# Two attention layers over 16 sequences on one core: first steps, stack transfers, ring of banks and item orders changed

### Which function is being tuned?

```python
def layer0(x, enc):                       # 16 heads of 8
    xn = rmsnorm(x, norm_w)
    q = heads(xn @ Wq); k, v = heads(enc @ Wkv)
    q_phi, k_phi = taylor(q @ Wqf), taylor(k @ Wkf)      # [1, x, quadratic]
    linear = (q_phi @ (k_phi.T @ v)) / (q_phi @ sum(k_phi) + 1e-6)
    k_win, v_win = heads(xn @ Wwin)
    window = softmax(where(j <= i and j >= i - 64, q @ k_win.T / sqrt(8), min)) @ v_win
    return x + concat(linear, window) @ Wout

def layer1(x, enc, mask):                 # 16 heads of 64
    q, k, v = rope(heads(x @ Wq)), rope(heads(enc @ Wk)), heads(enc @ Wv)
    out = softmax(where(mask, q @ k.T / 8, -1e9)) @ v
    return layernorm(x + out @ Wo) * gamma + beta
```

### Which lines change?

The single order is replaced by orders for steps 0, 1, 2, 3, 16, 17 and 18 and one each for the other even and odd steps. The ring numbers only the items that a step really has. Weights are all issued after step 0's items, in four groups. The setup of the linear keys' weights moves into `A.enc` of the first sequence, and the clearing of the stacks moves to VectorE after step 1. The stack's writes go from twelve transfers to six, with the three or two slots of one part in one transfer, for which `Wq` and `Wwin` are given with their columns ordered by dimension; its reads go from ten to eight. In the last step VectorE does both products and the sum of the query's rotation, of which GpSimd did two.

```diff
-ORDER = [(x.split(":")[0], int(x.split(":")[1])) for x in """
-    A.xT:0 B.s0:0 C.q0:0 B.d0:0 C.q1:0 A.qk:0 A.rest:0 A.enc:0 B.lin0:0 B.s1:0 B.lin1:0 B.s2:0 B.d1:0 A.mid:0
...
-    C.fin:0 C.y:1 B.cT:1 K.kT:1 B.op:1 B.xT:0 P.v3:1 B.xT:1 K.vo:1 C.fin:1
-""".split()]
+ORDERS = {
+    0: items("""
+        L.load:0 L.norm:0"""),
+    1: items("""
+        A.xT:0 L.load:0 A.enc:0 A.qk:0 A.rest:0 A.w0:0 A.emid:0 A.mid:0 A.w1:0 A.elo:0 A.load:0 A.vw:0 A.lo:0
+        A.w2:0 A.rd:0 L.norm:0"""),
+    2: items("""
+        A.xT:0 A.qk:0 A.enc:0 P.v0:1 A.vw:0 A.emid:0 A.rest:0 A.elo:0 B.s0:0 B.s1:0 B.d0:0 P.v1:1 A.mid:0
...
+    "even": items("""
+        A.xT:0 B.s0:0 B.d0:0 C.q0:0 B.s1:0 C.q1:0 A.enc:0 A.vw:0 B.d1:0 B.s2:0 B.s3:0 B.d2:0 A.emid:0
...
+    "odd": items("""
+        A.xT:0 B.s0:0 C.q0:0 B.d0:0 C.q1:0 A.qk:0 B.s1:0 A.rest:0 B.d1:0 B.lin0:0 B.lin1:0 B.lin2:0 A.vw:0
...
@@ class Step @@
-        n = RING.index((name, j))
-        bank = n % NRING
-        mine = sum(1 for m in range(bank, n + 1, NRING) if stage_of(self, RING[m][0]) is not None)
-        return bank, self.filled[bank] + mine
+        n = self.place[name, j]
+        return n % NRING, n // NRING + 1
@@ sync @@
+            def copies(dst, src, n):
+                wide = src.rearrange("p (a c) -> p a c", a=1).broadcast_to([128, dst.shape[0], n])
+                return sp.dma_start(dst.rearrange("i d h c -> (d h) i c")[:, :, 0:n], wide)
...
-                        for i in range(SLOTS):
-                            if Q_PARTS[i] == part:
-                                sp.dma_start(img[0][i].rearrange("d h c -> h d c")[:, :, 0:T], tile[:, 0:T]).then_inc(a_out[p], 16)
+                        copies(img[0][Q_SLOTS[part]], tile[:, 0:T], T).then_inc(a_out[p], 16)
...
-                            for k in range(NJ):
-                                block_at = W * (NJ * e + k)
-                                sp.dma_start(qst[p][r, :, k, e, :], qi[:, :, block_at:block_at + W]).then_inc(a_st[p], 16)
+                            of_k = qi[:, :, T * e // 2:T * e // 2 + T // 2].rearrange("r h (k t) -> r h k t", k=NJ)
+                            sp.dma_start(qst[p][r, :, :, e, :], of_k).then_inc(a_st[p], 16)
...
-            run_steps(sp, emit, {0: load_more, 1: load_last})
+            run_steps(sp, emit, {0: load_weights})
@@ vector @@
-            v.memset(qst[0][:, :, :, :, :], 0.0).then_inc(stacks_cleared, 1)
...
+            def split_values(st):
+                v.tensor_copy(ident_b[:, :], ident[:, :])
+                v.tensor_copy(window[:, :, 0, :], window_f[:, :, :]).then_inc(consts, 1)
+                clear(0)
                 for n in range(4):
                     dve.wait_ge(prep_ev, 6 + n)
                     v.tensor_tensor(out=wvo_r[:, 1, n, :].bitcast(F32R), in0=ring[:, 2 + n, :], in1=wvo_r[:, 0, n, :],
                                     op=ALU.subtract).then_inc(w_rest, 1)
+                clear(1)
...
                         v.tensor_tensor(out=qT[:, 2 * n:2 * n + 2, :], in0=r.rearrange("d (k t) -> d k t", t=T), in1=cos,
                                         op=ALU.mult).then_inc(ring_drained[bank], 1)
+                        if st.b is None:
+                            part = qs[:, n % 2, :].rearrange("d (k t) -> d k t", t=T)
+                            sin = sinT[:, :].rearrange("d (a t) -> d a t", a=1).broadcast_to([128, 2, T])
+                            v.tensor_tensor(out=part, in0=part, in1=sin, op=ALU.mult).then_inc(c_qp, 1)
...
+                            v.tensor_tensor(out=qT[:, 2 * n:2 * n + 2, :], in0=qT[:, 2 * n:2 * n + 2, :], in1=part, op=ALU.add).then_inc(c_qr, 1)
@@ gpsimd @@
-            def clear_odd(filled):
-                g.memset(qst[1][:, :, :, :, :], 0.0).then_inc(stacks_cleared, 1)
...
-                    if name in ("C.q0", "C.q1", "C.q2", "C.q3"):
+                    if name in ("C.q0", "C.q1", "C.q2", "C.q3") and st.b is not None:
```

More of the change, by code:

```diff
@@ L51 @@
 KS = 112
-Q_PARTS = (0, 0, 1, 1, 0, 2)
-K_PARTS = (0, 1, 0, 1, 2, 0)
+Q_SLOTS = (slice(0, 3), slice(3, 5), slice(5, 6))
+K_SLOTS = (slice(1, 6, 2), slice(0, 5, 4), slice(2, 3))
 BIG = 8e9
 NVO = 32
+CLEARED = (9, 17)
 class Batch:
@@ L62, in __init__, with first @@
         self.h, self.p = half, parity
+    @property
+    def first(self):
+        return self.h == 0 and self.p == 0
     def of(self, array):
@@ L99 @@
 NRING = 8
-RING = [x for x in ORDER if x[0] in (
+RINGED = (
     "A.xT", "A.qk", "A.vw", "A.enc", "P.k0", "P.k1", "P.v0", "P.v1", "P.v2", "P.v3", "K.kT", "B.s0", "B.s1", "B.s2", "B.s3",
     "B.lin0", "B.lin1", "B.lin2", "B.lin3", "B.t0", "B.t1", "B.t2", "B.t3", "B.pv", "B.lpv", "B.o", "B.cT", "B.op", "B.xT",
[1 row of a table removed]
[1 row of a table added]
 def stage_of(step, name):
@@ L114, with __init__, filled @@
 class Step:
-    def __init__(self, stages, filled, last=None):
+    def __init__(self, number, stages, last=None):
         self.l, self.a, self.b, self.c = stages
-        self.filled, self.last = filled, last
-    def ring(self, name, j):
-        n = RING.index((name, j))
-        bank = n % NRING
-        mine = sum(1 for m in range(bank, n + 1, NRING) if stage_of(self, RING[m][0]) is not None)
-        return bank, self.filled[bank] + mine
[L128 to L133, removed]
+        self.number, self.last = number, last
+        self.items = ORDERS.get(number, ORDERS["odd" if number % 2 else "even"])
+        self.items = [x for x in self.items if stage_of(self, x[0]) is not None]
+        ringed = [x for x in self.items if x[0] in RINGED]
+        self.start = last.end if last is not None else 0
+        self.end = self.start + len(ringed)
+        self.place = {x: self.start + n for n, x in enumerate(ringed)}
+    def ring(self, name, j):
+        n = self.place[name, j]
+        return n % NRING, n // NRING + 1
+    def filled(self, bank):
+        return (self.end - bank + NRING - 1) // NRING
 STAGES = 4
 def run_steps(eng, emit, after=None):
-    filled, step = [0] * NRING, None
+    step = None
     for s in range(NB + STAGES - 1):
         stages = [Batch((s - n) // 2, (s - n) % 2) if 0 <= s - n < NB else None for n in range(STAGES)]
-        step = Step(stages, filled, step)
+        step = Step(s, stages, step)
         emit(step)
-        filled = [x + y for x, y in zip(filled, step.fills())]
         if after and s in after:
-            after[s](filled)
+            after[s](step)
 def drained(eng, sems, step, name, j, own=None):
@@ L287, in build @@
         ring = pb("ring", [128, NRING, 512])
-        loaded = [sem(f"loaded{n}") for n in range(3)]
+        loaded = [sem(f"loaded{n}") for n in range(4)]
         cleared, stacks_cleared, consts = sem("cleared"), sem("stacks_cleared"), sem("consts")
@@ L317, in build @@
         block = es.enter_context(nc.Block())
-        n_loaded = [0, 0, 0]
+        n_loaded = [0, 0, 0, 0]
         @block.sync
@@ L333, in _ @@
[L333 to L342, removed]
@@ L344, in load_last, with load_weights @@
-            def load_last(filled):
-                sp.wait_ge(stacks_cleared, 8)
-                load(2, qs[:, :, :], w1k.rearrange("c (a n) -> c a n", a=2))
-                for p in range(2):
[L348 to L355, removed]
+            def load_weights(st):
+                load(0, wq_s[:, :], wq)
+                load(0, nw_s[:, :], norm_w.rearrange("(p a) -> p a", a=1))
+                load(0, wwin_s[:, :], wwin)
+                load(1, qfT[:, 0, :], wqf)
+                load(1, kfT[:, 0, :], wkf)
+                load(1, blocks[:, :], tab_blocks)
+                load(1, wkv_s[:, :], wkv)
+                load(1, window_f[:, :, :], tab_window)
+                load(1, eps_col[:, :], tab_eps)
+                load(2, ka[:, :, :], w1v.rearrange("c (a n) -> c a n", a=2))
+                load(2, kb[:, :, :].rearrange("p a (k n) -> p (a k) n", n=D), w1o.rearrange("(k p) n -> p k n", p=128))
+                load(2, wout_s[:, :, :], wout.rearrange("(k p) n -> p k n", p=128))
+                load(2, big3[:, :], tab_big)
+                load(3, qs[:, :, :], w1k.rearrange("c (a n) -> c a n", a=2))
+                load(3, qT[:, 0:4, :].rearrange("c k t -> c (k t)"), w1q)
+                for p in range(2):
+                    load(3, cosk[S * p:S * p + S, :], tab_rope[0])
+                    load(3, sink[S * p:S * p + S, :], tab_rope[1])
+                load(3, cosT[:, :], tab_rope_t[0])
+                load(3, sinT[:, :], tab_rope_t[1])
+                load(3, sel[:, :], tab_sel)
+                load(3, gamma_s[:, :], gamma.rearrange("(a n) -> a n", a=1).broadcast_to([128, D]))
+                load(3, beta_s[:, :], beta.rearrange("(a n) -> a n", a=1).broadcast_to([128, D]))
@@ L357, in emit @@
             def emit(st):
-                for name, j in ORDER:
+                for name, j in st.items:
                     b = stage_of(st, name)
-                    if b is None:
-                        continue
                     p = b.p
```

(72 more changed lines are left out.)

116 lines of the change are left out of this document (71 added, 45 removed), and 2 rows, old and new, of tables (RING, RINGED).

### Where does the old version spend its time?

How to read it: one execution, slowest core, us unless ns; L and a number is a source line. 1 busy time by engine, 2 the same in 40 slices (tenths; PEclk the granted TensorE clock), 3 DMA queues, 4 the chain that set the end, 5 groups by cost and what they waited for, 6 DMA issues and landing times.

```text
span 645.3 us, 17066 instructions
## 1 busy us (share of the span) xinstructions
PE 554.2 (86%) x6333; PEld 482.9 (75%) x6333; DVE 537.8 (83%) x1236; ACT 371.1 (58%) x761; POOL 325.2 (50%) x349
## 2 busy tenths in 40 slices
PE   1452998999899989999899989998999989998845
PEld 0341877879787879788787878797988878777744
DVE  6625889898989897999989888989899898978643
ACT  1120685766667575757576665757575756656521
POOL 5303054646546473646464653656373646456363
PEclk9999999999999999999999989999999999999978
DMA  4194677473565447483758355474848374740100
GB/s 138 27 120 122 110 132 111 98 116 68 105 101 109 63 112 98 116 101 81 117 101 120 65 111 88 100 78 116 100 106 110 82 118 83 112 66 3 42 1 9
DMA packets 151127, 59.00 MB, mean 91 GB/s; under 512 B 83334, under 2 KB 148614, under 8 KB 151046
## 3 DMA queue, kind: packets, MB, share of 16 engines
q1 hardware_dynamic: 151046, 57.91, 51.9%
HBM read 33.23 MB, written 16.25 MB: 77 GB/s over the span
## 4 chain that ended last, share of the span: by engine, by line
PE 56%; DVE 13%; POOL 12%; issue 9%; ACT 4%; SPq 4%; DMA 1%; POOLq 0%; ACTq 0%; DVEq 0%
PE ring L637 9%; POOL qT L1003 7%; PE ring L622 7%; PE ring L560 5%; PE ring L569 5%; PE ring L629 5%; POOL qs L1000 4%; PE ring L596 3%; DVE mx L869 3%; PE ring L577 3%; ACT qs L748 2%; PE ring L436 2%; PE ring L620 2%; PE ring L542 2%; PE ring L438 2%
## 5 line engine op out<-in xcount | busy, mean ns | idle before, releaser
L1008 POOL TENSOR_TENSOR pex<-pex,rsum 128x512 f32<-128x512 f32 x64 | 66.1, 1042 | 115.4 <-DVE rsum L930 115.4
L1003 POOL TENSOR_TENSOR qT<-qT,qs 128x512 f32<-128x512 f32 x64 | 81.5, 1273 | 24.4 <-DVE qT L907 17.2
L748 ACT COPY qs<-ring 64x512 f32<-64x512 f32 x128 | 74.2, 580 | 31.7 <-PE ring L438 27.8
L1000 POOL TENSOR_TENSOR qs<-qs,sinT 128x512 f32<-128x512 f32 x64 | 81.7, 1276 | 20.6 <-ACT qs L748 20.6
L724 ACT ACTIVATE pt<-ring 128x512 f32<-128x512 f32 x128 | 75.0, 595 | 24.5 <-PE ring L560 23.8
L869 DVE TENSOR_REDUCE mx<-ring 128x4 f32<-128x512 f32 x128 | 86.0, 681 | 2.7 <-PE ring L545 2.1
L753 ACT ACTIVATE pex<-pex 128x512 f32<-128x512 f32 x64 | 40.4, 631 | 79.5 <-DVE pex L920 79.5
L876 DVE TENSOR_TENSOR pw<-ring,mx 128x512 f32<-128x512 f32 x128 | 85.1, 676 | 0.1
L560 PE MATMUL ring<-ident,pw 128*128 128x128 f32 x512 | 76.0, 276 | 0.9 <-DVE qT L907 0.2
L622 PEld LDWEIGHTS ring<-kbd,qT 128*128 128x128 f32 x512 | 69.8, 198 | 2.5
L622 PE MATMUL ring<-kbd,qT 128*128 128x128 f32 x512 | 70.0, 281 | 0.0
(11 more groups left out here) (161 smaller groups left out, 1349.0 us busy)
## 6 DMA issues: line engine op xcount, KB each, us to landing
vo<-vpair SPq DMA_DIRECT2D x32, 256.0 KB, 3.6
qst<-stack SPq DMA_DIRECT2D x64, 96.0 KB, 4.8
kst<-stack SPq DMA_DIRECT2D x16, 384.0 KB, 7.3
qlin<-stack SPq DMA_DIRECT2D x32, 192.0 KB, 6.1
kst<-stack SPq DMA_DIRECT2D x16, 288.0 KB, 5.2
stack<-hi SPq DMA_DIRECT2D x48, 80.0 KB, 2.1
stack<-hi SPq DMA_DIRECT2D x48, 64.0 KB, 2.1
stack<-mid SPq DMA_DIRECT2D x32, 80.0 KB, 2.2
```

Source lines behind the costliest of these rows:

```text
L748: last = cp(qs[64 * e:64 * e + 64, n % 2, :], r[64 - 64 * e:128 - 64 * e, :])
L1000: g.tensor_tensor(out=part, in0=part, in1=sin, op=ALU.mult).then_inc(c_qp, 1)
L1003: g.tensor_tensor(out=qT[:, 2 * n:2 * n + 2, :], in0=qT[:, 2 * n:2 * n + 2, :], in1=part, op=ALU.add).then_inc(c_qr, 1)
L1008: g.tensor_tensor(out=pex[:, i, :].rearrange("t (h s) -> t h s", s=S), in0=pex[:, i, :].rearrange("t (h s) -> t h s", s=S), in1=rs, op=ALU ...
```

### What were the times without the change?

| | |
|---|---|
| time, median of 3 runs | 650.19 us (649.59 to 655.9) |
| profiled execution, own time | 647.16 us |
| its span in the profile | 645.3 us |
| busy: TensorE, its weight loads | 554.2 us (86%), 482.9 us (75%) |
| busy: VectorE | 537.8 us (83%) |
| busy: ScalarE, GpSimd | 371.1 us (58%), 325.2 us (50%) |
| DMA | 151127 packets, 59.00 MB |

### What did the forecast say?

The prediction took TensorE and VectorE as near their limit in mid-run and a chain of scalings, stack transfers and late weights as holding the start. Its sum was 650 - 20 (start) - 3 (last step) - 8 (steady steps) = 619 us, range 602 to 636.

### Faster or slower?

Faster: a run takes 4.5% less time than it did.

The changed kernel takes 622.68 us (median of 4 runs, 622.62 to 623.1) beside 650.63 us of the kernel before on the same chip: a ratio of 0.9554, 95% interval 0.951 to 0.9598, or 4.5% faster. The profiled execution took 622.62 us, its span is 620.8 us for 645.3.

What follows compares the result with a forecast made beforehand.

Steps and rivals of the forecast that it cites:

- The scalings end near 8 us: At the start, VectorE's two scalings, 9.68 us beside GpSimd's clearing, were to end near 8 us once the clearing moved.
- First scores at 44 us, 20 us gained: In the first steps, first window scores were to come at 44 us for 64.02, 20 us gained, all on the path.
- the term for the clears in their new place: In the first steps, clears and the split of values between the first two A stages, counted within first scores at 44 us.
- Fewer stack transfers as a gain: At the start, six of twelve stack writes and two of ten reads removed: stacks written near 26 us, read near 37.
- Late weights on the path: At the start, weights issued last at 50 us, landing 4.51 us later, hold VectorE's second batch; all now issued in step 0.
- Half a microsecond a step in the steady steps: In the steady steps, rings without gaps and separate orders give half a microsecond each, 8 us of 16 steps; the uncertain term.
- Two to three microseconds in the last step: In the last step, three VectorE operations per query group replace GpSimd's two, about 2.1 us a group: 2 to 3 us gained.
- The way to 660 us: New even and odd orders make TensorE and VectorE wait 2 us more in each of 16 steps; slower by over 1%: 0.02.

### Why was the prediction right in its total, and where it was not?

The forecast was 619 us, from 20 us gained in the first steps, 3 in the last and 8 in the steady ones. Measured were 622.68 us for 650.63. The events named here are the starts of VectorE's scaling that writes `xnT`, at the head of stage A, once for each sequence. The main cause is the start: of the 24.5 us by which the profiled span became shorter, 14.45 lie before the first `xnT` (23.59 us before, 9.14 after), and 9.2 of those are one wait, that of two VectorE scalings of 0.48 us for GpSimd's clears of the four odd stacks (9.66 us in the timeline). In the kernel before, moving those clears behind the second step's items, with TensorE's wait for them taken away, brought the first `xnT` 9.5 us and the second 9.3 us forward and the time to 641.82 us from 652.39. The other 5.1 us are the earlier sum of the input's squares on ScalarE (5.60 for 10.73 us), by the input's earlier place in the queue and by the setup of the linear keys' weights, which no longer stands before it; this is read from the two traces, and neither was tried alone.

The second cause is the orders: with the single old order from the third step on the changed kernel took 633.75 us, 11 us more. The third is the last step's rotation on VectorE, 3 us.

- **The scalings end near 8 us, no longer held by the clears.** They ended at 8.0 us. That step held.
- **First scores at 44 us, 20 us gained.** This is the step that failed: VectorE's first maximum of the scores came at 50.68 us, for 61.10 in the kernel before, 10.4 us gained, and up to the third `xnT` the first steps gave 15.2 us (85.56 to 70.33). The transfers had been counted, but the term for the clears in their new place was too small. VectorE has to write 22 KB of each partition for the even stacks and again for the odd ones, 5.5 us a time with the issue between them. The second time (33.37 to 38.89 us) it does so between the split of the values and the casts, behind which its order puts stage A of the second sequence. With the even clears at VectorE's very start, where it is idle, and the odd ones in their place, the second `xnT` came at 34.30 us for 39.95 and the kernel took 617.02 us, for 622.18 of one on the same chip that differed from the changed kernel only in its transfers. That makes up the 5 us that were missing.
- **The starting point of that term was misread too.** The forecast took 64.02 us, from the chain of waits, as the first scores of the kernel before. TensorE had made its first ones at 47.3 us (in the changed kernel 49.57, later and not earlier), and VectorE took their maximum at 61.10 us, because its fixed order had put the late weights' casts (54.85 us, after 13.06 us idle) in front. A chain names the link that held the end, not the first event of its kind.
- **Fewer stack transfers as a gain.** With all twelve writes and ten reads back the kernel took 622.18 us, and its third `xnT` came at 70.76 us for 70.33. They give nothing in total.
- **Late weights on the path.** They were, for the kernel before: even with its clears moved, VectorE idled 9.91 us for them. But between the first and the second `xnT` their earlier issue gave only 1.7 us (32.5 to 30.8 us), because the clears filled the idle time; with the clears out of the way too the stretch is 25.0 us.
- **Half a microsecond a step in the steady steps, 8 us of sixteen.** Over twelve steps 5.9 us were measured, half a microsecond each, so the size was right. The reason was half wrong: with the old order on the ring without gaps an odd and an even step took 33.8 and 36.0 us, as before, so under that order the ring gives nothing; with the new orders they took 32.5 and 36.3 us. These took 12.2 us of TensorE's waits for the rotated queries away (100 to 560 us) and gave 4.9 us back in waits for the normalized weights. TensorE is now busy for 66.0 and VectorE for 64.0 of a pair's 68.8 us, so little is left there. That the sum comes out at half a microsecond a step is in part luck: about 1.6 of the 5.9 us is a stretch of 3.4 us at half clock that the profiled execution of before had and that of after had not, and the first of the twelve steps lost 1.3 us.
- **Two to three microseconds in the last step.** Right, with the new orders: with the rotation put back on GpSimd the kernel took 625.95 us, and its stretch after the fifteenth `xnT` was 3.0 us longer. What the forecast left out is the own orders for the first and last steps: with the even and odd ones in their place the kernel took 627.64 us, 1.9 us lost between the second and the third `xnT` and 2.1 after the fifteenth.
- **The way to 660 us**, orders that cost 2 us a step, did not occur: the regular pair of steady steps is 1 us shorter than before.

The medians moved by 28 us for a forecast 31, and the profiled pair by 24.5, since the profiled execution of before (647.16 us) lay 3.5 us under its median. On the profiled pair the terms missed by 4.8 us in the first steps and by 2.1 us in the steady ones, which had been counted over sixteen and measured over twelve. On the medians the miss is only 3 us, because the kernel before varies by 6 us from execution to execution (649.59 to 655.9) and its median lies above the profiled one; the reasoning has no part in that.

### What carries over to other kernels?

In the start of a pipelined kernel, look for a short VectorE operation with a length far beyond its own, and for a run of GpSimd work that starts with it: here it cost nothing where VectorE waited for something else later, and all of its length where the chain hung on it. Work that is moved off a chain has to be placed against the chain that remains: 5.5 us of clears went from one blocked place to another, while VectorE had 5.6 us idle at its very start. Fewer and larger transfers gave nothing here, where the queue's issue time ended no wait that was last. A faster operation in the last step gave its 3 us only with an order of items in which it was waited for.

### What did the runs show of the hardware?

- A VectorE scaling with its operands in SBUF stood still for four GpSimd clears in a row (9.66 us for 0.48), in two kernels and at two places, and was not let in between one clear and the next. The section "Who interferes with whom" of the page "SBUF — State Buffer" of the Trainium skill has the lock last for one whole instruction; by that, an estimate from the first clear's 3.52 us, about 3.4 us would have been lost, where 9.2 were, and the measurement decides.
- VectorE still loses time beside GpSimd in the changed kernel. Between the second `xnT` and the products that wait for it, a cast takes 1.91 us and a subtraction 2.42, which for the first sequence took 0.28 and 0.42 us; beside them GpSimd subtracts the second layer's weights, 2.65 and 2.39 us. All of this is on the chain that ended last, and what moving it would give was not tried.
- The same clear takes 3.52 us on GpSimd, as 4096 bf16 elements per partition, and 1.76 us on VectorE, where the timeline shows it as 2048 words of 32 bits. The section "Zero memsets can be issued as uint32 (trn2)" of the page "VectorE: DVE Perf Modes" of the Trainium skill has this form, and the trace agrees.
- A row of full granted clock at the very start may be no reading. In the kernel before the first slices show it, and yet a matmul that moves 256 columns took 0.42 us there, and the window's matmul of 512 columns 0.63 us at 65.09 us and 0.38 at 67.96; in the changed kernel the first of these, of 256 columns, took 0.42 us at a granted 0.50 (45.29 us) and 0.28 us at 1.00 (78.24 us):

```profile
61.47 0.42 PE L437 MATMUL ring<-xnL,wq_r 128*128 128x256 f32 x1
```

```profile
45.29 0.42 PE L488 MATMUL ring<-xnL,wq_r 128*128 128x256 f32 x1
...
78.24 0.28 PE L488 MATMUL ring<-xnL,wq_r 128*128 128x256 f32 x1
```

- The clock in the last step differs from kernel to kernel. In the changed kernel it was granted at 0.50 from 591.7 to 605.2 us, after 6.9 us in which TensorE was busy for 2.8, and again from 612.1 to 615.5 us, where the last group of matmuls took 3.33 us. In the kernel before it was at 0.50 from 618.8 to 625.4 us and from 629.2 to 632.4, and the last group ran at full clock and took 2.04 us. The rotation does not decide this: with it back on GpSimd the last group still took 3.26 us, and with the even and odd orders alone and the rotation on VectorE 2.04. The windows view of the changed kernel and, in the second fence, of the one before:

```profile
591.70:605.20 13.50, 7.80 (x33) 7.17 (x34) 7.51 (x14) 3.06 (x5) 2.04 (x2) 0.50 0.00 0
...
612.10:615.50 3.40, 2.81 (x14) 2.52 (x12) 0.52 (x2) 0.00 (x0) 0.00 (x0) 0.50 0.09 24
```

```profile
638.00:640.10 2.10, 2.02 (x16) 1.86 (x16) 0.00 (x0) 0.00 (x0) 0.46 (x1) 1.00 0.11 31
```
